# The third cross attention of a four-layer block: its stream over heads laid out anew, and its fill

**Trace summary.** The page is one execution under the profiler, slowest core; times in us unless marked ns, Lnnn a source line. Parts: engine busy times, 40 slices in busy tenths (PEclk is TensorE's granted clock), DMA queues, the critical chain, the costliest instruction groups (busy, mean ns, idle before and its releaser), DMA issues.

```text
span 1586.2 us, 20700 instructions
## 1 busy us (share of the span) xinstructions
PE 1253.6 (79%) x7707; PEld 812.6 (51%) x7707; DVE 1114.3 (70%) x2379; ACT 786.2 (50%) x1291; POOL 244.4 (15%) x237
## 2 busy tenths in 40 slices
PE   2478888888445439999999767998998988987792
PEld 1235545544224424444444334767767867775671
DVE  5887777772787884666666688786786786715668
ACT  1155666556223226999999722343343343333550
POOL 3701111110002020000000112120111102102360
PEclk9999999999556757999999977999999999998995
DMA  7000000000000003343434100000000000000010
GB/s 201 1 1 1 1 1 1 1 1 1 0 0 1 11 4 127 130 151 131 152 132 144 40 1 1 1 1 1 1 1 1 1 1 1 1 1 27 28 54 26
DMA packets 29278, 54.87 MB, mean 35 GB/s; under 512 B 3598, under 2 KB 21307, under 8 KB 25083
## 3 DMA queue, kind: packets, MB, share of 16 engines
q1 hardware_dynamic: 29178, 53.56, 10.1%
HBM read 52.21 MB, written 1.31 MB: 34 GB/s over the span
## 4 chain that ended last, share of the span: by engine, by line
PE 59%; DVE 25%; issue 6%; ACT 5%; POOL 4%; SPq 0%; DMA 0%; POOLq 0%; DVEq 0%; ACTq 0%
PE psum L1922 10%; PE psum L1461 7%; DVE l_QA L544 5%; PE psum L1448 4%; PE psum L1450 4%; PE psum L1449 4%; PE psum L1903 3%; PE psum L1904 3%; PE psum L861 3%; PE psum L1870 2%; PE psum L1859 2%; PE psum L1860 2%; PE psum L1883 2%; PE psum L787 1%; PE psum L749 1%
## 5 line engine op out<-in xcount | busy, mean ns | idle before, releaser
L376 POOL TENSOR_TENSOR rstd<-ve,mhalf 128x2 f32<-128x2 f32 (+3 forms) x60 | 53.6, 894 | 1088.7 <-DVE ve L367 1088.6
L1807 ACT ACTIVATE l_PT<-psum 128x512 f32<-128x512 f32 x192 | 112.5, 597 | 191.5 <-PE psum L1904 189.0
L544 DVE TENSOR_REDUCE l_QA<-psum 128x1 f16<-128x512 f32 x256 | 168.0, 687 | 42.4 <-PE psum L787 41.4
L1922 PEld LDWEIGHTS psum<-l_V,l_PT 128*128 128x128 f32 x1536 | 182.2, 192 | 17.1 <-issue 10.0
L1922 PE MATMUL psum<-l_V,l_PT 128*128 128x65 f32 x1536 | 184.0, 271 | 0.0
L666 ACT ACTIVATE l_PT<-psum 128x1024 f32<-128x1024 f32 x128 | 130.8, 1029 | 64.9 <-PE psum L845 63.9
L1685 DVE TENSOR_REDUCE l_nm<-psum 128x1 f32<-128x768 f32 x128 | 118.3, 952 | 47.8 <-PE psum L1884 45.6
L1538 DVE SCALAR_TENSOR_TENSOR e_a<-e_v,e_cg 128x512 f32<-128x512 f32 x128 | 88.6, 692 | 84.6 <-ACT e_v L1504 84.6
L787 PE MATMUL psum<-l_KT,l_QT 128*128 128x512 f16 x256 | 102.2, 403 | 46.3 <-DVE l_QA L544 41.0
L1461 PE MATMUL psum<-e_a,e_wT 128*128 128x512 f32 x258 | 132.4, 596 | 0.0
L1903 PE MATMUL psum<-l_QHH,l_KHL 128*128 128x256 f16 x384 | 94.8, 276 | 18.4 <-ACT l_PT L1807 15.6
(11 more groups left out here) (388 smaller groups left out, 2460.3 us busy)
## 6 DMA issues: line engine op xcount, KB each, us to landing
e_C<-comb_rows SPq DMA_DIRECT2D x32, 1024.0 KB, 4.6
e_wn<-in_L_ffn_w SPq DMA_DIRECT2D x33, 128.0 KB, 2.0
l_m<-in_mask_Bx1xSxS_if SPq DMA_DIRECT2D x8, 512.0 KB, 3.8
e_wn<-in_L_ffn_w SPq DMA_DIRECT2D x33, 64.0 KB, 2.0
padb<-in_mask_BxS_ik SPq DMA_DIRECT2D x1, 1024.0 KB
out<-X SPq DMA_DIRECT2D x2, 512.0 KB, 3.2
X<-in_x SPq DMA_DIRECT2D x1, 896.0 KB, 11.3
Wkv<-in_L_xattn_Wkv SPq DMA_DIRECT2D x1, 512.0 KB
```

Source lines behind the costliest of these rows:

```text
L544: dve.tensor_reduce(QA[:, u, n % QT, n // QT, NEGMAX:NEGMAX + 1], bk(4 + n % 2), AX.X, ALU.max, negate=True).then_inc(S["l0_max"], 1)
L1922: ins = pe.matmul(bk(2 + c % 2)[:, at:at + HD2 + 1], PT2[:, h % 2, t, j * P:(j + 1) * P], V2[:, u, t, h, :], start=(t == 0), stop=(t == KB ...
```

**Starting point.**

- time, median of 3: 1582.92 us
- the profiled execution: time, span: 1588.06 us, 1586.2 us
- busy: PE, PEld, DVE, ACT, POOL: 1253.6, 812.6, 1114.3, 786.2, 244.4 us
- experts' last addition to `x` ends, this attention begins: at 902.5 us
- last addition of this attention to `x` ends: at 1440.9 us
- PE, DVE, ACT and POOL busy between 1100 and 1150 us: 48.98, 37.20, 17.53, 7.75 us of 50
- granted clock of TensorE, 1100 to 1150 us: 0.97

**Task.**

```python
xn, ln = layer_norm(ctx, gamma_x, beta_x), layer_norm(layer_norm0(x), gamma_l, beta_l)
q = heads(ln @ Wq) * 64 ** -0.5                    # 8 heads, 256 x 64
k = concat(rope(heads((xn @ Wkv)[..., :512])), heads((ln @ Wkv)[..., :512]))   # 768 x 64
v = concat(heads((xn @ Wkv)[..., 512:]), heads((ln @ Wkv)[..., 512:]))
out = softmax(q @ k.T) @ v                         # scores in float32
x = x + merge_heads(out) @ Wo
```

**Patch.** Every batch's scores are computed once, with queries on the partitions, from the high halves of the queries and then their low halves against a stack of high and low halves of the keys. VectorE takes the maximum of each tile in PSUM, ScalarE takes the exponential with the maximum as its bias and sums it on the way, GpSimd divides by the sum in SBUF, TensorE transposes the result through one PSUM bank (12 blocks per head), and ScalarE copies it out. In the product with the values these are now stationary, 64 columns wide, and the probabilities move, 256 columns at a time; the two heads of a pair write to the two halves of one bank's partitions. Scores run two heads ahead of the transposes, across batches too. The first batch's context is normalised inside the expert stage, and the first batch's projections come in another order, with the keys of the context ahead of the queries. Rotated keys are cut to half precision by ScalarE in place of VectorE; GpSimd's copies of keys and the DMA of the maxima are gone.

```diff
+        cn = sb("l2_cn", [P, KT, D])
...
                 for n in range(UNITS):
                     u, c, k, done = n // NCH, n % NCH, n % 2, i * UNITS + n + 1
+                    if i == E1 // 2 - 4 and n == 4:
+                        stats(dve, own, ctiles, at=QT).then_inc(S["l2_c0"], 1)
+                    if i == E1 // 2 - 3 and n == 4:
+                        dve.wait_ge(S["l2_c0"], 2)
+                        normalise(dve, ctiles, cn, at=QT).then_inc(S["l2_cn"], 1)
...
-        KH1 = sb("l2_KH1", [P, 2, H2, NK2], F16, at=l2)
-        O2 = sb("l2_O", [P, QT, H2, HD2], at=l2)
+        NP2 = 4
+        P2 = sb("l2_P", [P, NP2, QT, NK2], at=l2)
+        PT2 = sb("l2_PT", [P, NP2, KB2, SQ], at=l2)
+        AHEAD = 2
...
+            def divide(b, h):
+                s = h % NP2
+                pool.wait_ge(S["l2_E"], b * TILES2 + QT * (h + 1))
+                pool.tensor_tensor(rs2[:, s, :], sum2[:, s, :], mone[:], ALU.pow).then_inc(S["l2_rs"], 1)
+                pool.wait_ge(S["l2_rs"], b * H2 + h + 1)
+                pool.nop(nofuse=True)
+                for j in range(QT):
+                    ins = pool.tensor_scalar(P2[:, s, j, :], P2[:, s, j, :], rs2[:, s, j:j + 1], None, ALU.mult)
+                ins.then_inc(S["l2_Pn"], 1)
...
+            def maximum(b, h, j):
+                dve.wait_ge(S["l2_S"], b * TILES2 + QT * h + j + 1)
+                s = h % NP2
+                dve.tensor_reduce(nm2[:, s, j:j + 1], s_tile(j), AX.X, ALU.max, negate=True).then_inc(S["l2_max"], 1)
...
+            def turn(own, b, u, first=False, prepare=True, norm=True):
+                for h in range(H2):
+                    score = prepare or h + AHEAD < H2
+                    if h == 3 and not first:
+                        add(b - 1)
+                    if score:
+                        maximum(b, h + AHEAD, 0)
+                        maximum(b, h + AHEAD, 1)
+                    if h == 0 and norm:
+                        moments(own, b + 2)
+                    if h == 1 and prepare:
+                        query_lows(b + 2, 1 - u)
+                    if h == 2 and prepare:
+                        latent_key_lows(b + 2, 1 - u)
+                    if 4 <= h and prepare:
+                        key_lows(b + 2, 1 - u, h - 4)
+                    if 3 <= h < 7 and prepare:
+                        rotate(b + 2, h - 3)
+                    if h == 7 and norm:
+                        first_norm(own, b + 2, b + 3)
+                    if h == 7 and norm:
+                        second_norm(b + 3)
...
+            def exponential(b, h, j):
+                act.wait_ge(S["l2_max"], b * TILES2 + QT * h + j + 1)
+                s = h % NP2
+                act.activation(P2[:, s, j, :], s_tile(j), ACT.Exp, bias=nm2[:, s, j:j + 1],
+                               accum_out=sum2[:, s, j:j + 1]).then_inc(S["l2_E"], 1)
+            def transposed(b, h, k, first=False):
+                if k == 0 and h % 2 == 0 and not (first and h < 4):
+                    act.wait_ge(S["l2_AV"], b * NC2 + h // 2 - 1)
+                n = h * (KB2 // 2) + k
+                act.wait_ge(S["l2_T"], b * GROUPS2 + n + 1)
+                act.activation(PT2[:, h % NP2, 2 * k:2 * k + 2, :], bk(0).rearrange("p (k q) -> p k q", q=SQ),
+                               ACT.Copy).then_inc(S["l2_PT"], 1)
+            def heads_out(b, c, first=False):
+                act.wait_ge(S["l2_AV"], b * NC2 + c + 1)
+                if c == 0 and not first:
+                    act.wait_ge(S["y"], 2 * B + b)
+                act.activation(O2T[:, c, :], bk(1)[:, 0:SQ], ACT.Copy).then_inc(S["l2_oT"], 1)
...
+            def turn(b, u, first=False, prepare=True):
                 for h in range(H2):
+                    score = prepare or h + AHEAD < H2
+                    if h < 4 and h % 2 == 0 and not first:
+                        heads_out(b - 1, 2 + h // 2)
+                    if h >= 4 and h % 2 == 0:
+                        heads_out(b, h // 2 - 2, first)
+                    transposed(b, h, 0, first)
+                    if h == 0:
+                        values(b + 1, u, range(4, KB2))
+                    if h == 1 and prepare:
+                        queries(b + 2, 1 - u)
+                    if h == 2 and prepare:
+                        latent_keys(b + 2, 1 - u)
+                    if 4 <= h < 7 and prepare:
+                        key_highs(b + 2, 1 - u, h - 4)
+                    if h == 7 and prepare:
+                        values(b + 2, 1 - u, range(0, 2))
+                    transposed(b, h, 1)
+                    if h == 0 and prepare:
+                        tokens(b + 2)
+                    if h == 7 and prepare:
+                        key_highs(b + 2, 1 - u, 3)
+                    if score:
+                        exponential(b, h + AHEAD, 0)
+                        exponential(b, h + AHEAD, 1)
+                    if h == 7 and prepare:
+                        values(b + 2, 1 - u, range(2, 4))
+                    transposed(b, h, 2)
+            turn(0, 0, first=True)
+            for b in range(1, B - 2):
+                turn(b, b % 2)
             turn(B - 2, 0)
             turn(B - 1, 1, prepare=False)
+            heads_out(B - 1, 2)
+            heads_out(B - 1, 3)
...
+            def scores(b, u, h, j, first=False):
+                if j == 0 and h % 2 == 0:
+                    pe.wait_ge(S["l2_K"], NC2 * b + h // 2 + 1)
+                if j == 0 and h == 0:
+                    pe.wait_ge(S["l2_h"], 2 * b + 2)
+                if not (first and h == 0):
+                    pe.wait_ge(S["l2_E"], b * TILES2 + QT * h + j - 1)
+                s = s_tile(j)
+                for q, start in ((QHH, True), (QLM, False)):
+                    for cut in (slice(0, 512), slice(512, NK2)):
+                        ins = pe.matmul(s[:, cut], q[:, u, h, j * P:(j + 1) * P], KHL[:, u, h, cut], start=start, stop=not start)
+                ins.then_inc(S["l2_S"], 1)
+            def transposes(b, h, k, first=False):
+                n = h * (KB2 // 2) + k
+                if k == 0:
+                    pe.wait_ge(S["l2_Pn"], b * H2 + h + 1)
+                if not (first and n == 0):
+                    pe.wait_ge(S["l2_PT"], b * GROUPS2 + n)
+                for a in range(2):
                     for j in range(QT):
+                        ins = pe.transpose(bk(0)[:, a * SQ + j * P:a * SQ + (j + 1) * P],
+                                           P2[:, h % NP2, j, (2 * k + a) * P:(2 * k + a + 1) * P], ident[:])
+                ins.then_inc(S["l2_T"], 1)
+            def attend(b, u, c, t, first=False):
+                if t == 0:
+                    pe.wait_ge(S["l2_PT"], b * GROUPS2 + (c + 1) * KB2)
+                    if not (first and c == 0):
+                        pe.wait_ge(S["l2_oT"], b * NC2 + c)
+                    if c == 0:
+                        pe.wait_ge(S["l2_V"], KB2 * (b + 1))
+                for r in range(2):
+                    ins = pe.matmul(bk(1)[HALF[r], 0:SQ], V2[:, u, t, 2 * c + r, :], PT2[:, (2 * c + r) % NP2, t, :],
+                                    start=(t == 0), stop=(t == KB2 - 1))
+                if t == KB2 - 1:
+                    ins.then_inc(S["l2_AV"], 1)
+            def project(b):
+                pe.wait_ge(S["l2_oT"], b * NC2 + NC2)
                 for j in range(QT):
                     for c in range(NC2):
+                        ins = pe.matmul(bk(6)[:, j * P:(j + 1) * P], O2T[:, c, j * P:(j + 1) * P], Wo2[:, c, :],
                                         start=(c == 0), stop=(c == NC2 - 1))
                 ins.then_inc(S["y"], 1)
...
+            pe.wait_ge(S["e1_x"], 1)
+            pe.wait_ge(S["l2_cn"], 1)
+            for t in range(KT):
+                ins = pe.transpose(bk(6)[:, t * P:(t + 1) * P], cn[:, t, :], ident[:])
+            ins.then_inc(S["l2_ct"], 1)
+            pe.wait_ge(S["l2_cnT"], 1)
+            for c, bank in ((0, 6), (1, 4)):
+                pe.matmul(bk(bank), Wkv2[:, c * P:(c + 1) * P], cnT[:], start=True, stop=True)
+                pe.matmul(bk(bank + 1), Wkr2[:, c * P:(c + 1) * P], cnT[:], start=True, stop=True).then_inc(S["l2_k"], 1)
+            pe.wait_ge(S["l2_ln"], 1)
+            for j in range(QT):
+                ins = pe.transpose(bk(0)[:, j * P:(j + 1) * P], ln[:, j, :], ident[:])
+            ins.then_inc(S["l2_lt"], 1)
+            queries(1, bank=0)
+            latent_keys(1, bank=2, wait=False)
+            pe.wait_ge(S["l2_kr"], 1)
+            pe.matmul(bk(6), Wkv2[:, 2 * P:3 * P], cnT[:], start=True, stop=True)
+            pe.matmul(bk(7), Wkr2[:, 2 * P:3 * P], cnT[:], start=True, stop=True).then_inc(S["l2_k"], 1)
+            pe.wait_ge(S["l2_QL"], 1)
+            pe.wait_ge(S["l2_Kl"], 1)
+            scores(0, 0, 0, 0, first=True)
+            pe.wait_ge(S["l2_kr"], 2)
+            scores(0, 0, 0, 1, first=True)
+            scores(0, 0, 1, 0)
+            keys(1, 3)
```

(188 more changed lines are left out.)

266 lines of the change are left out of this document (72 added, 194 removed).

**After the run.** New time over old: 0.9675, so faster.

The changed kernel takes 1530.95 us (median of 4 runs, 1527.06 to 1535.46) against 1582.89 us, a ratio of 0.9675 with a 95% interval of 0.9647 to 0.9704: 52 us less. 1523 us were predicted, within 1492 to 1556 us. Its profiled execution took 1535.46 us.

What follows compares the result with a forecast made beforehand. TensorE was taken to bound the attention; savings of 34 us in seven turns and 31 in the fill, less 5 lost in the last turn, gave 1583 - 60 = 1523 us, range 1492 to 1556 us.

Steps and rivals of the forecast that it cites:

- seven turns: Attention's turns before the last: each should take 56.5 us where additions came every 61.3 us, saving 34 us over seven.
- the fill: Stretch ahead of the attention's first turn: estimated at 35 us for 66, a saving of 31 us.
- the last turn: Attention's final turn, without projections to fill its waits: should take 48 us for 42.7, a loss of 5 us.
- strongest risk: Products with the values: if two heads' blocks do not run side by side, about 10 us more a turn, ending near 1603 us.
- TensorE's work was to fall by 6 us: Each turn: cheaper products with the values and one score pass gone, against added transposes, net some 6 us saved on TensorE.
- 96 new transposes of the probabilities: Each turn on TensorE: 96 transposes at about 0.12 us add 11.5 us, less 1.2 us for those that fall away.
- The score pass that went: Each turn on TensorE: one pass over 768 columns goes, about 0.32 us for each of 16 tiles, or 5 us.
- 1 to 2 us of further waits: Each turn: transposes wait for copies through the single bank, with two exponentials between copies; 1 to 2 us beyond the earlier waits.
- The statement that TensorE bounds the turn: Attention: TensorE was taken as its bound, being busy for 48.98 of 50 us in the middle of it.

**Why the prediction held, and where its terms missed.**

The prediction had TensorE as the engine that bounds this attention, and summed three terms: 34 us less in seven turns, 31 us less in the fill, 5 us more in the last turn, 60 us in all. The traces show 36.4, 25.8 and 8.2 us, 54.0 in all, and the runs 52 us.

The main cause of the gain is less work for TensorE in each turn. It worked 57.2 of 61.3 us in a turn before and works 52.6 of 56.3 us now; the turn lost 5.0 us, 4.6 of them TensorE's. Of these, 0.8 us are its clock, which the prediction did not count: before the change it fell in every other turn, 62.2 us for 60.5, and now it stays at 1.00. What carries the other 3.8 us is that the values became the stationary operand, 64 columns wide, and that the two heads of a pair run side by side in TensorE. The prediction named this as its strongest risk: if they did not run side by side, the time would end near 1603 us. With the same products put in an order in which no two neighbours lie side by side, twelve of them took 2.80 us in place of 1.51, the turn 65.87 us in place of 56.33, and the kernel 1603.6 us. Without the two running side by side the change would have been slower than the kernel before. The Trainium skill, "TensorEngine Tiling (Array Packing)", section "Theoretical Speedup", gives up to twice the rate where the stationary operand has at most 64 columns. This trace agrees: 2.80 over 1.51 is 1.85.

Inside the turn two terms missed and offset each other, so it is in part luck that the turn came so near to its forecast (56.3 us for 56.5). TensorE's work was to fall by 6 us; it fell by 4.6, and by 3.8 at a full clock. The 96 new transposes of the probabilities were put at 0.12 us each; they are busy for 0.154 us each, 14.8 us a turn for 11.5. The score pass that went was put at 5 us; a pass of the same size, left out of the changed kernel, took 3.3 us of busy time with it. Busy times of neighbours overlap, so these do not add up exactly to the miss. And 1 to 2 us of further waits were added for the one PSUM bank through which the transposes go; the waits went from 4.1 to 3.7 us.

The statement that TensorE bounds the turn proved too simple for the changed kernel. Work added to the products with the values, 10.3 us a turn, lengthened the turn by 9.5 us: they stand behind the last wait of a head. Work taken from the scores did not shorten it on average: with the second score pass left out, TensorE was busy for 3.3 us less in a turn, and the average turn stayed at 56.25 us. In heads 1 and 2 of a turn's eight, counted from 0, TensorE waits for ScalarE's copy out of the one transposes' bank, and head 1 takes 7.70 us with or without the pass; in the heads that project keys it had no wait, and they lost about 0.3 us each. At a full clock a turn fell to 55.43 us, but TensorE's granted clock now dropped in part of every other turn (0.67 over 5.2 us), which made that turn 1.63 us longer than its neighbour. So another chain holds part of the turn: by the trace it is ScalarE's copies and other work, though no run changed these. GpSimd's is off the path of the changed kernel: with its multiplication left out its busy time fell from 46 to 16 us a turn and two turns by 0.09 us. With the second pass left out as well it is not quite off: without the multiplication head 6 fell from 8.19 to 7.43 us, as VectorE's subtractions beside it got shorter and TensorE's wait of 0.71 us for them went. Yet the turn came to 57.8 us, because the clock fell in heads 1 and 2 (0.82 over each).

The step that missed most is the fill: 35 us were put down for it, and it takes 42.2. Its direction was right and so was the reason, that only two heads' scores and not 16 tiles' maxima stand ahead of the first turn: with the first context normalised after the expert stage and the queries projected ahead of the keys, as before, but the stream over heads kept, the fill takes 49.3 us against 68.0 before the change. The early context and the keys ahead of the queries bring the other 7.1 of the 25.8 us. What the prediction left out is TensorE's clock. TensorE worked 0.77 of 5 us, and after that its granted clock was 0.50, the lower of its two levels (1.2 GHz). With ten products whose result is not used put into TensorE's waits, the clock stayed at 1.00 there and the fill took 38.9 us. That is 3.3 of the 7.2 us, or 1.6 against the run with the products not side by side, whose unchanged fill took 40.5 us. For the remaining 3.9 us VectorE is the likely cause, as it is busy for 4.83 and 4.45 of 5 us in two stretches of that fill, but no run took it apart.

The last turn was to take 48 us and takes 49.9. Before the change it took 41.7 us by the cut at its first transposes, so the loss there is 8.2 and not 5 us. It has no projections to fill TensorE's waits: TensorE works 40.3 of 49.9 us, where it worked 36.6 of 41.7.

**What to carry to other kernels.**

See which operand of a product is the narrower one: with its 64 columns made stationary and two outputs placed in the two halves of the partitions, neighbours in the instruction order run side by side, and here the order alone decided whether they did (1.51 or 2.80 us for twelve). An engine busy for 93% of a stretch may share the limit with one that is less busy: ScalarE worked 42 of 56 us, yet TensorE waited for its copies in heads 1 and 2. Before cutting more work from the busiest engine, ask where in its order the work stands: behind a head's last wait, 10.3 us cost 9.5; ahead of it and beside another engine's chain, 3.3 us less gave 0.9 us at a full clock, and the clock took that back. And where the clock fell, compare head by head: from the length of a whole turn it could not be seen that GpSimd's multiplication held part of head 6.

**What the runs showed of the hardware.**

GpSimd takes 2.20 us at the least for a float32 multiplication of 128x768 by one scalar per partition. Some VectorE instructions with both inputs in SBUF take longer while it runs. VectorE's groups over the seven turns, with GpSimd's multiplications:

```profile
L1694 DVE TENSOR_TENSOR l_ka<-l_ka,l_kb 128x512 f32<-128x512 f32 x28 | 22.5, 803 | 1.0
L1691 DVE TENSOR_TENSOR l_ka<-psum,cosT 128x512 f32<-128x512 f32 x28 | 19.4, 692 | 8.0 <-PE psum L1934 7.4
```

And without them:

```profile
L1694 DVE TENSOR_TENSOR l_ka<-l_ka,l_kb 128x512 f32<-128x512 f32 x28 | 19.4, 693 | 1.0
L1691 DVE TENSOR_TENSOR l_ka<-psum,cosT 128x512 f32<-128x512 f32 x28 | 19.4, 692 | 8.0 <-PE psum L1934 7.4
```

The sum of two SBUF tensors goes from 693 to 803 ns on average, the product that reads PSUM stays at 692 ns. The mean hides two cases: the 7 sums that begin while a multiplication runs take 1.12 to 1.14 us, the other 21 take 0.69. The narrower subtraction of two SBUF tensors (64x512) took 1.00 to 1.01 us in 7 of the 42 cases that begin during a multiplication, and 0.69 us in the rest. The Trainium skill, "SBUF — State Buffer", section "SBUF: two separate sides", says that VectorE and GpSimd hold one pair of ports in turn, each for a whole instruction, and that VectorE needs it for two SBUF inputs or its two-port modes. This trace agrees on which instructions can grow, but not that they wait for the other's end: a sum that began 0.31 us into a multiplication of 2.21 us took 1.13 us and ended 0.77 us ahead of it. In the changed kernel it cost nothing, since VectorE had the time; with the second score pass left out it was part of what held head 6.
